# A recommender tower on one core: GpSimd's gathers for the second tile are put behind the rows that VectorE picks for the first

## The chip, the cores and the metric

The kernel runs on one core of one Trainium2 chip. The metric is device time in microseconds (us) for one execution. Engines are called as in the profile: PE is TensorE, DVE is VectorE, ACT is ScalarE, POOL is GpSimd, and SP is SyncE, which here only issues transfers.

## What is computed

The reference looks up 32 rows of 16 numbers for each of 1024 samples, runs three layers of a compressed interaction network over them, adds the dense inputs, and ends in a small perceptron:

```
e = stack([tbl_0[ids[:, 0]], ..., tbl_31[ids[:, 31]]], axis=1)      # (1024, 32, 16)
xk = e
for W in (W0, W1, W2):                                              # (32, 32, 64), (32, 64, 64), (32, 64, 64)
    xk = relu(einsum('bmd,bhd,mhk->bkd', e, xk, W))
    outs.append(sum(xk, axis=2))
h = concat([concat(outs, axis=1), dense_ctx], axis=1)               # (1024, 208)
y = relu(relu(h @ W_top1 + b_top1) @ W_top2 + b_top2) @ W_top3      # (1024, 1)
```

Everything is in 32-bit floats.

## The kernel before

**Tiles and blocks.** The 1024 samples are eight tiles of 128. A tile is cut into two halves of eight of the 16 embedding columns; such a half is called a block, so there are blocks 0 to 15. In a block, layer 0 takes two pairs and layers 1 and 2 take eight pairs each. A pair is one product of 128 x 2048 elements, made by DVE into `z_dve` (line 483, five buffers) or by POOL into `z_pool` (line 439, three buffers), and eight matmuls of 128 x 512 with which PE sums it up over the partitions (`pair`, line 878). ACT spreads PE's result back over the partitions as the factor of the next layer: for DVE's products into PSUM (`xq`, lines 637 and 645), for POOL's into `xs` (line 637). POOL makes one product of each layer in block 0, and two of layer 1 and one of layer 2 in each later block. POOL also makes the small product `z_extra` of layer 0 (line 445).

**Embedding rows.** The rows of tile 0 come in two ways. Nineteen small tables are loaded whole by SP, in six batches (`BATCHES`, line 21), and the rows are picked out of them on the chip: PE multiplies a one-hot matrix with each table (line 929), DVE masks (line 562) and reduces (line 572); the last reduction of each batch raises the semaphore `rows_picked`, which reaches 6 with the last batch. The other thirteen tables of tile 0, and all 32 of each later tile, are read by POOL with one indirect DMA a table (`gather`, line 422), which fetches 128 rows of 64 bytes. The first 16 gathers of a tile raise the semaphore `gathered[0]` and the other 16 raise `gathered[1]`.

**POOL's order.** POOL's program is written out by hand and runs in order: constants, thirteen gathers of tile 0, the first eighteen of tile 1 (`gather_later(0, GATHER_FIRST)`, line 458), then waits for `w_summed` and `mlp_ordered` (buffers that it will write over), and then for each block: the wait for `xs`, its product or products of layer 1, some gathers, `extra`, some gathers, the wait for the next `xs`, its product of layer 2, and some gathers. The counts stand in `gathers(b)` (line 70): 9, 1 and 12 in block 0; 12, 2 and 8 in block 1.

**Who needs tile 1 early.** PE transposes the first half of tile 1's rows (`transpose_half(1, 0)`, lines 962 and 1055) in block 0, after the third pair of layer 1; it waits there for sixteen landed gathers of tile 1. The second half's transposes come after the seventh pair of layer 2 of block 0 (line 1072). ACT copies the transposed rows (line 731) and writes them to memory, from where SP loads them for the next blocks.

**After the last pick.** When `rows_picked` is 6, DVE copies tile 0's first half (line 595), makes some small masks and the layer 0 weights (lines 597 to 610), and makes the very first layer 0 product in another layout straight from the rows (lines 618 and 622, both inputs in SBUF). PE transposes that (line 954), ACT copies it into `z_dve` (line 709), and PE runs layer 0 of block 0.

The lines that a sentence doesn't tell:

```
gather_later(0, GATHER_FIRST)                       # 458, GATHER_FIRST = 18
pool.wait_ge(w_summed, 2)                           # 459
pool.wait_ge(mlp_ordered, 3)                        # 460
...
for i, (v, j) in enumerate(l1_order(blk(t, k))):    # 1052, PE, layer 1
    cin_pair(1, t, k, v, j, i)
    if k == 0 and i == 2 and first_tile:
        transpose_half(1, 0)                        # waits for gathered[0] >= 16 * 16
```

Of the kernel before, what the change touches and what calls it, by code (L numbers as in the profile page):

```python
# [20 lines left out]
BATCHES = ((17, 20, 21, 23), (18, 19, 22), (2, 3, 4), (7, 8, 9), (10, 13, 26), (28, 29, 30))  # L21
# [14 lines left out]
def cin_tower(nc, dense_t, ids, tables, w0, w1, w2, wt1, bt1, wt2, bt2, wt3, out):  # L36
# [25 lines left out]
    def pool_l1(b):  # L62

        return (3,) if b == 0 else (0, 1)

    def pool_l2(b):

        return (3,)

    def gathers(b):  # L70

        return (9, 1, 12) if b == 0 else (12, 2, 8) if b == 1 else (12, 2, 2)
# [77 lines left out]
    with ExitStack() as ctx:  # L150
# [6 lines left out]
        def sem(name):  # L157
            return ctx.enter_context(nc.semaphore(name))
# [95 lines left out]
        rows_picked = sem("rows_picked")  # L254
# [57 lines left out]
        def x0b_ready(t, s, j):  # L312

            first = 2 * 4 * 16 if s == 0 else 4 * 16
            return x0b_in[s][j // 2], 4 * 16 * t + first
# [104 lines left out]
        @block.gpsimd  # L420
        def _(pool):
            def gather(rows, t, f, done):
                nc.gpsimd.indirect_dma_start(  # L423
                    out=rows[:, D * f:D * f + D], out_offset=None, in_=tables[f],
                    in_offset=bass.IndirectOffsetOnAxis(ap=ids_all[:, t, f:f + 1], axis=0)).then_inc(done, 16)

            def gather_later(i0, i1):
                for i in range(i0, min(i1, (TILES - 1) * M)):
                    t, f = 1 + i // M, i % M
                    if f % HM == 0 and t > 1:  # L430
                        pool.wait_ge(emb_transposed, GRP * (t - 1) + HG * (f // HM + 1))
                    gather(emb, t, f, gathered[f // HM])

            def multiply(l, b, j):
                pool.wait_ge(*x0b_ready(b // 2, b % 2, j))
                n = zp_before[l, b, j]
                if n >= ZP_SLOTS:
                    pool.wait_ge(zp_used, n + 1 - ZP_SLOTS)
                nc.gpsimd.tensor_tensor(z_pool[:, n % ZP_SLOTS, :, :], x0b[b % 2][:, 2 * j:2 * j + 2, :],  # L439
                                        xs[:, :].unsqueeze(1).broadcast_to([P, 2, N]), ALU.mult).then_inc(zp_made, 1)  # L440

            def extra(b):
                pool.wait_ge(ext_in, 32 * b)
                pool.wait_ge(ze_used, b)
                nc.gpsimd.tensor_tensor(z_extra[:, :], x0_lo[:, :], x0_hi[:, :], ALU.mult).then_inc(ze_made, 1)  # L445

            nc.gpsimd.memset(ident[:, :], 0.0).then_inc(ident_zeroed, 1)
            pool.wait_ge(ident_zeroed, 1)
            nc.gpsimd.affine_select(out=ident[:, :], in_=ident[:, :], compare_op=ALU.not_equal, fill=1.0, base=0,
                                    pattern=[[-1, P]], channel_multiplier=1).then_inc(ident_ready, 1)  # L450
            nc.gpsimd.iota(line_no_i[:, :], pattern=[[0, 1]], base=0, channel_multiplier=1).then_inc(numbers_made, 1)
            nc.gpsimd.iota(row_no_i[:, :], pattern=[[1, 10]], base=0, channel_multiplier=0).then_inc(numbers_made, 1)
            pool.wait_ge(ids_in, 16)
            for g in GROUPS:
                for f in range(M // GRP * g, M // GRP * g + M // GRP):
                    if f not in rows_in:
                        gather(emb0, 0, f, gathered0[g])
            gather_later(0, GATHER_FIRST)
            pool.wait_ge(w_summed, 2)
            pool.wait_ge(mlp_ordered, 3)  # L460
            g = GATHER_FIRST
            for b in range(BLOCKS):
                n1, n2, n3 = gathers(b)
                pool.wait_ge(xs_x1_ready, b + 1)
                for j in pool_l1(b):
                    multiply(1, b, j)
                gather_later(g, g + n1)
                if b < LAST:
                    extra(b + 1)
                gather_later(g + n1, g + n1 + n2)  # L470
                pool.wait_ge(xs_x2_ready, b + 1)
                for j in pool_l2(b):
                    multiply(2, b, j)
                gather_later(g + n1 + n2, g + n1 + n2 + n3)
                g += n1 + n2 + n3
# [665 lines left out]
```

## Time and profile before

| what | value |
|---|---|
| time, median of 3 runs | 667.72 us (665.8 to 668.26) |
| the profiled execution: its time | 669.12 us |
| the profiled execution: its span in the trace | 667.3 us |
| PE busy | 608.0 us, 91% of the span |
| DVE busy | 569.8 us, 85% |
| POOL busy | 454.4 us, 68% |
| ACT busy | 357.9 us, 54% |
| mean granted TensorE clock | 0.972 |
| DMA | 119.82 MB, mean 180 GB/s |

The profile is of one execution. Its span runs from the first instruction to the last; the time of the same execution is 1.8 us longer than that, and 1.4 us above the median of the three runs. In the rows below, a time is counted from the start of the span. A line of the timeline is an instruction or a run of like instructions: start, duration, engine, line of the kernel, operation, what is written from what, how many, and in brackets how long the engine had been idle before it and what ended the idle time.

### The profile page before, as it was taken

What the parts mean: (1) busy time and instruction counts of PE and PEld (TensorE: products, weight loads), DVE (VectorE), ACT (ScalarE), POOL (GpSimd) and SP (SyncE); (2) the same over time, 40 slices, a digit from 0 to 9 for tenths busy, and PEclk for the clock granted to TensorE, in tenths of its full rate; (3) what the DMA queues carried; (4) which work ended last, traced back from release to release, by engine and by line L of the source; (5) the groups of instructions that cost most, each with busy time, mean ns of one, the idle gap of its engine ahead of it and who ended that gap; (6) DMA issues with size and microseconds to landing.
All of it is one profiled execution on the core that took longest, in us unless ns stands there. A gap on an engine that the chain in (4) does not pass through costs nothing. (4 is left out here: it accounts for less than half of the span.)

```text
span 667.3 us, 9152 instructions
## 1 busy us (share of the span) xinstructions
PE 608.0 (91%) x3172; PEld 247.9 (37%) x3172; DVE 569.8 (85%) x336; ACT 357.9 (54%) x669; POOL 454.4 (68%) x307
## 2 busy tenths in 40 slices
PE   3499849979999999799999999999999999999978
PEld 3342313314343343434333343434443443434324
DVE  5759974986989899878989999898989898999963
ACT  0084921816647392655737393837647382929251
POOL 6786887787869784886969777787878080615220
PEclk9699978979999999899999999999999999999999
DMA  7899679697595969688495979779795969492000
GB/s 178 201 232 280 143 222 214 187 209 186 151 214 179 208 192 217 187 198 222 126 226 167 212 201 206 219 168 212 196 246 143 201 202 212 170 202 50 1 0 1
DMA packets 60175, 119.82 MB, mean 180 GB/s; under 512 B 15271, under 2 KB 33734, under 8 KB 60054
## 3 DMA queue, kind: packets, MB, share of 16 engines
q1 hardware_dynamic: 41798, 111.02, 66.5%
q10 hardware_dynamic: 10768, 6.53, 3.8%
q0 software_dynamic: 7584, 1.96, 3.5%
q8 instruction: 13, 0.21, 0.1%
q14 instruction: 12, 0.10, 0.1%
HBM read 115.27 MB, written 5.25 MB: 181 GB/s over the span
## 5 line engine op out<-in xcount | busy, mean ns | idle before, releaser
L483 DVE TENSOR_TENSOR z_dve<-xq,x0b 128x2048 f32<-128x2048 f32 x209 | 464.5, 2283 | 73.5 <-ACT xq L637 38.2
L878 PE MATMUL acc<-z_dve,w_cin 128*64 128x512 f32 x1672 | 378.9, 597 | 12.0 <-DVE z_dve L483 11.9
L439 POOL TENSOR_TENSOR z_pool<-x0b,xs 128x2048 f32<-128x2048 f32 x47 | 213.5, 4557 | 114.9 <-ACT xs L637 113.5
L423 POOL DMA_INDIRECT emb<-in_tbl_dram,ids_all x224 | 220.7, 985 | 70.4 <-issue 67.4
L878 PEld LDWEIGHTS acc<-z_dve,w_cin 128*64 128x64 f32 x1672 | 121.9, 137 | 237.3 <-issue 187.1
L645 ACT ACTIVATE xq<-acc 32x512 f32<-32x512 f32 x256 | 144.4, 564 | 3.4
L637 ACT ACTIVATE xq<-acc 64x512 f32<-64x512 f32 x128 | 73.0, 570 | 122.0 <-DVE z_dve L483 61.9
L878 PE MATMUL acc<-z_pool,w_cin 128*64 128x512 f32 x376 | 93.2, 630 | 13.7 <-POOL z_pool L439 13.7
L637 ACT ACTIVATE xs<-acc 64x512 f32<-64x512 f32 x128 | 75.8, 592 | 8.6 <-POOL z_pool L439 6.2
L483 DVE TENSOR_TENSOR z_dve<-xq,x_rot 128x2048 f32<-128x2048 f32 x30 | 67.2, 2281 | 0.0
L878 PE MATMUL acc<-z_dve,w_sym 128*64 128x512 f32 x256 | 58.0, 593 | 0.2 <-DVE z_dve L483 0.2
L878 PEld LDWEIGHTS acc<-z_pool,w_cin 128*64 128x64 f32 x376 | 27.4, 142 | 69.0 <-issue 58.8
L689 ACT COPY xq<-x_rep 128x512 f32<-128x512 f32 x30 | 16.6, 586 | 59.3 <-DVE z_dve L483 59.3
L878 PEld LDWEIGHTS acc<-z_dve,w_sym 128*64 128x64 f32 x256 | 18.2, 137 | 36.9 <-issue 35.5
L731 ACT COPY emb_t<-psm 128x256 f32<-128x256 f32 x14 | 5.2, 370 | 40.2 <-PE psm L966 40.2
L893 PE MATMUL acc<-z_extra,w_extra 128*64 128x128 f32 x256 | 16.8, 274 | 5.4 <-POOL z_extra L445 5.4
L893 PEld LDWEIGHTS acc<-z_extra,w_extra 128*64 128x64 f32 x256 | 14.9, 137 | 15.1 <-issue 8.0
L929 PE MATMUL acc<-x_rot,z_dve 125*128 125x128 f32 (+1 forms) x38 | 9.1, 400 | 10.3 <-DMA x_rot<-in_tbl_dram 10.3
L423 POOL DMA_INDIRECT x0b<-in_tbl_dram,ids_all x13 | 12.5, 959 | 5.5 <-issue 3.7
L995 PE MATMUL psm<-h,wt_s 128*128 128x128 f32 x112 | 15.9, 301 | 0.0
L758 ACT COPY y_row<-psm 1x128 f32<-1x128 f32 x8 | 2.0, 255 | 25.2 <-PE psm L1002 24.7
L995 PEld LDWEIGHTS psm<-h,wt_s 128*128 128x128 f32 x112 | 14.6, 211 | 1.9 <-issue 1.9
(97 smaller groups left out, 225.9 us busy)
## 6 DMA issues: line engine op xcount, KB each, us to landing
x0b<-x0t SPq DMA_DIRECT2D x120, 512.0 KB, 8.7
x_rot<-x0t SPq DMA_DIRECT2D x60, 512.0 KB, 7.6
x_rep<-x0t SPq DMA_DIRECT2D x15, 512.0 KB, 5.2
x0b<-x0t SPq DMA_DIRECT2D x16, 256.0 KB, 7.7
emb<-in_tbl_dram,ids_all POOLq DMA_INDIRECT x224
x0t<-emb_t ACTq DMA_DIRECT2D x28, 128.0 KB, 2.3
w_cin<-in_L_rec_W_dram SPq DMA_DIRECT2D x16, 64.0 KB
x_lo<-x0t SPq DMA_DIRECT2D x15, 64.0 KB
```

The source lines that it names most:

```text
L423: nc.gpsimd.indirect_dma_start(out=rows[:, D * f:D * f + D], out_offset=None, in_=tables[f], in_offset=bass.IndirectOffsetOnAxis(ap=ids_al ...
L439: nc.gpsimd.tensor_tensor(z_pool[:, n % ZP_SLOTS, :, :], x0b[b % 2][:, 2 * j:2 * j + 2, :], xs[:, :].unsqueeze(1).broadcast_to([P, 2, N]), ...
L483: nc.vector.tensor_tensor(z_dve[:, base % Z_SLOTS, :, :], in0.unsqueeze(1).broadcast_to([P, 2, N]), in1, ALU.mult).then_inc(z_made, 1)
L637: ins = nc.scalar.activation(out_tile[K * half:K * half + K, NH * side:NH * side + NH], acc[l][K * side:K * side + K, :], ACT.Relu)
L645: ins = nc.scalar.activation(out_tile[Q * r:Q * r + Q, NH * side:NH * side + NH], acc[l][row:row + Q, :], ACT.Relu)
L689: ins = nc.scalar.copy(bank(k - 1, 2)[:, NH * side:NH * side + NH], x0_rep[:, NH * side:NH * side + NH])
L731: nc.scalar.copy(emb_t[:, HG * h:HG * h + HG, :], psm[:, HALF:2 * HALF].rearrange("p (g b) -> p g b", g=HG)).then_inc(emb_copied, 1)
L758: nc.scalar.copy(y_row[0:1, :], psm[0:1, 0:P]).then_inc(y_copied, 1)
L878: ins = nc.tensor.matmul(acc[l][K * side:K * side + K, :], weights[c], z[:, c, NH * side:NH * side + NH], start=start and c == 0, stop=sto ...
L893: ins = nc.tensor.matmul(acc[0][K * side:K * side + K, NE * e:NE * e + NE], w_extra[:, EXTRA // 2 * side + e, :], z_extra[:, :], start=Fal ...
L929: ins = nc.tensor.matmul(acc[i % 3][:, col:col + rows_in[f] * D], hot[i][:, P * n:P * n + P], small[f], start=True, stop=True)
L995: ins = nc.tensor.matmul(psm[:, P * jc:P * jc + P], wt2_s[:, c, jc, :], h1[:, c, :], start=c == 0, stop=c == JC1 - 1)
```

## The change

One wait is added to POOL's program, between the thirteen gathers of tile 0 and the eighteen of tile 1. `len(BATCHES)` is 6, so the wait ends when DVE has reduced the last batch of rows of tile 0.

```
@@ -455,6 +455,7 @@
                 for f in range(M // GRP * g, M // GRP * g + M // GRP):
                     if f not in rows_in:
                         gather(emb0, 0, f, gathered0[g])
+            pool.wait_ge(rows_picked, len(BATCHES))
             gather_later(0, GATHER_FIRST)
             pool.wait_ge(w_summed, 2)
             pool.wait_ge(mlp_ordered, 3)
```

## Rows read from the trace of the kernel before

**Rows 1.** The page, part 1: busy time of each engine, share of the span, instructions.
```profile
PE 608.0 (91%) x3172; PEld 247.9 (37%) x3172; DVE 569.8 (85%) x336; ACT 357.9 (54%) x669; POOL 454.4 (68%) x307
```

**Rows 2.** The timeline of POOL from 19 to 91 us.
```profile
19.88 0.94 POOL L423 DMA_INDIRECT emb<-in_tbl_dram,ids_all  x1 [0.30 <-issue]
...
28.61 1.04 POOL L423 DMA_INDIRECT emb<-in_tbl_dram,ids_all  x1 [0.30 <-issue]
29.96 0.95 POOL L423 DMA_INDIRECT emb<-in_tbl_dram,ids_all  x1 [0.30 <-issue]
31.21 8.55 POOL L423 DMA_INDIRECT emb<-in_tbl_dram,ids_all  x1 [0.30 <-issue]
40.07 0.94 POOL L423 DMA_INDIRECT emb<-in_tbl_dram,ids_all  x1 [0.30 <-issue]
...
46.31 0.94 POOL L423 DMA_INDIRECT emb<-in_tbl_dram,ids_all  x1 [0.30 <-issue]
...
48.80 0.94 POOL L423 DMA_INDIRECT emb<-in_tbl_dram,ids_all  x1 [0.31 <-issue]
53.67 4.56 POOL L439 TENSOR_TENSOR z_pool<-x0b,xs 128x2048 f32<-128x2048 f32 x1 [3.92 <-ACT xs L637]
58.38 0.99 POOL L423 DMA_INDIRECT emb<-in_tbl_dram,ids_all  x1 [0.15 <-issue]
...
71.01 4.55 POOL L439 TENSOR_TENSOR z_pool<-x0b,xs 128x2048 f32<-128x2048 f32 x1
...
90.46 8.98 POOL L439 TENSOR_TENSOR z_pool<-x0b,xs 128x2048 f32<-128x2048 f32 x2
```

**Rows 3.** The timeline of DVE from 24 to 39 us.
```profile
24.03 0.93 DVE L562 SCALAR_TENSOR_TENSOR z_dve<-row_no,row_of,acc 128x160 f32<-128x160 f32 x3 [4.32 <-PE acc L929]
...
26.58 1.83 DVE L572 TENSOR_REDUCE x0b<-z_dve 128x16 f32<-128x160 f32 x6
28.55 0.29 DVE L595 COPY x0b<-x0b 128x256 f32<-128x256 f32 x1
...
30.24 0.69 DVE L610 TENSOR_TENSOR w_extra<-w_ex,extra_mask 128x512 f32<-128x512 f32 x1
30.84 7.90 DVE L618 TENSOR_TENSOR x0b<-x0b 128x512 f32<-128x512 f32 x8
```

**Rows 4.** The timeline of PE from 55 to 103 us.
```profile
55.09 0.44 PE L966 MATMUL psm<-ident,emb 128*128 128x128 f32 x2
...
63.30 1.89 PE L878 MATMUL acc<-z_dve,w_cin 128*64 128x512 f32 x8
65.02 3.60 PE L878 MATMUL acc<-z_dve,w_sym 128*64 128x512 f32 x16
...
95.13 3.68 PE L878 MATMUL acc<-z_pool,w_cin 128*64 128x512 f32 x8 [8.78 <-POOL z_pool L439]
99.49 3.68 PE L878 MATMUL acc<-z_pool,w_cin 128*64 128x512 f32 x8 [0.68 <-POOL z_pool L439]
```

**Rows 5.** The timeline of ACT from 65 to 70 us.
```profile
65.24 2.31 ACT L637 ACTIVATE xq<-acc 64x512 f32<-64x512 f32 x4 [9.22 <-PE acc L878]
67.58 2.40 ACT L637 ACTIVATE xs<-acc 64x512 f32<-64x512 f32 x4
```

**Rows 6.** DMA issues, 3 to 20 us: POOL's gathers of tile 0, us to landing.
```profile
x0b<-in_tbl_dram,ids_all POOLq DMA_INDIRECT x13, 4.3
```

**Rows 7.** DMA queues, POOL's queue: 55.3 to 65 us, then 55.3 to 66 us.
```profile
q0 software_dynamic: 9, 0.00, 0.3%
...
q0 software_dynamic: 32, 0.01, 0.6%
```

**Rows 8.** Stretches of time for PE: length, busy, PEclk, DMA share, GB/s.
```profile
91.00:95.00 4.00, 0.00 (x0) 0.50 0.97 304
...
104.00:105.00 1.00, 1.00 (x6) 0.71 1.03 209
```

**Rows 9.** The page, part 3: POOL's queue over the whole span.
```profile
q0 software_dynamic: 7584, 1.96, 3.5%
```

More of the change, by code:

```diff
@@ L457, in _ @@
                         gather(emb0, 0, f, gathered0[g])
+            pool.wait_ge(rows_picked, len(BATCHES))
             gather_later(0, GATHER_FIRST)
```

## The prediction

> **What bounds the kernel now.** I read the page's busy times first. PE is busy for 91% of the span and DVE for 85% [rows 1]: in the long run PE sets the pace, and a delay that reaches PE is not made good later, since every other engine's work is released by PE's results. So the question is only what the added wait does before PE's steady state begins, and I went on to the timelines of the first 105 us, engine by engine.
>
> POOL's timeline [rows 2] shows the eighteen gathers of tile 1. They start at 19.88, one every 1.25 us, and seven have been issued by the time DVE reduces its last rows, at 26.58 + 1.83 = 28.41 us [rows 3]. The tenth takes 8.55 us instead of 0.94, and it is the one that starts at 31.21, just after DVE's eight products of line 618 began at 30.84; they end at 38.74, and the gather ends at 39.76. The eighth also took 0.10 more than its neighbours, under the copy of line 595. The eighteenth ends at 48.80 + 0.94 = 49.74. Then POOL is idle for 3.92 us until ACT has spread `xs`. **That idle time is all the slack POOL has.** Behind it come the product at 53.67, nine gathers, `z_extra` and one gather, the product at 71.01 without any idle time, twelve gathers, and two products at 90.46, again without idle time.
>
> PE's timeline [rows 4] shows what depends on this: at 95.13 PE has been idle for 8.78 us, waiting for the first of these two products. From 53.67 to 95.13 it is POOL, not PE, that sets the time, and from 95.13 PE sets it. Lateness of POOL's product at 71.01 therefore goes one to one into the end.
>
> ACT's rows [rows 5] give the other input of that product: its factor `xs` is spread from 67.58 to 69.98, after PE's layer 1 of block 0 ended at 65.02 [rows 4]. It is ready 1.03 us before POOL takes it.
>
> **The change, part by part.** Nothing is removed. One wait is added, and what queues behind it on POOL is the eighteen gathers (eighteen DMAs on POOL's queue), then all the rest of POOL's program. No transfer of SP or ACT is moved.
>
> *The wait itself.* It ends at 28.41 plus the hop of a semaphore, so the first gather of tile 1 starts at about 28.5 to 28.6, in the place of the eighth, at 28.61. From there the timetable is the one of now: the second goes at 29.96, the third at 31.21 and is caught by line 618 until 39.76, the fourth goes at 40.07. So the whole row of gathers is late by seven places: 7 x 1.25 = 8.74 us. The sixteenth starts at 46.31 + 8.74 = 55.05, and the eighteenth ends at 58.48.
>
> Here a rule is to be weighed. The copy of line 595 and line 618 held a gather, yet the gather of 29.96 took only 0.95 us though DVE's line 610, which has two SBUF inputs, ran under it from 30.24 to 30.93 [rows 2, 3]. The Trainium skill (GPSIMD Engine Reference, "Key points") says that GpSimd shares its SBUF interfaces with VectorE and contends with instructions in a two-port mode or with two SBUF inputs. By that rule, read strictly, line 610 should hold the second gather as well, and pass it straight on to line 618. The row shows that an overlap late in a gather doesn't hold it. I go by the row; the rule's case is a rival below.
>
> *POOL's path.* 58.48 replaces 53.67 as the start of POOL's first product: + 4.81 us (8.74 less the slack of 3.93). If nothing else were late, the product of 71.01 would start at 75.82.
>
> *PE's path.* PE transposes the first half of tile 1 at 55.09 [rows 4] and needs sixteen landed gathers. A gather lands well after it is issued, and two rows bound by how much. The thirteen of tile 0 took 4.3 us (median) [rows 6]. For the stretch in question there is a count: POOL's queue moved 7584 packets for 237 gathers [rows 9], 32 each; after the gather of 58.38, 9 packets had moved by 65 us and exactly 32 by 66 us [rows 7]. So that gather landed 6.6 to 7.6 us after its issue, behind the loads of SP. I take 7.0, since the sixteenth would be issued at 55.05 in the same stretch. It lands at about 62.05, and **PE stands still from 55.09 to 62.05**, where it doesn't wait today.
>
> After that PE has the transposes (0.37 us to the next pair) and five pairs of layer 1 to do, at 65.02 - 63.30 = 1.72 us each, 8.97 us in all; DVE's products for them are ready, as its five buffers let it run ahead. That ends at 71.0. But the clock comes on top. After 8.78 us of idle PE was granted 0.50, that is 1.2 GHz [rows 8], and a pair took 3.68 us instead of 1.89 [rows 4]; working without a break from 99.49, it got the other level, 2.4 GHz, back at about 104.6 (the mean of that microsecond is 0.71). A stand of 7 us should do the same. Taking 5.1 us of work at half speed costs 2.55 us. The bounds: nothing, if the clock stays up, and 4.7 us, half of the whole 95.13 to 104.6. Layer 1 then ends at 73.6 instead of 65.02, + 8.6 us.
>
> *Where the paths meet.* ACT's `xs` is ready at 69.98 + 8.6 = 78.6. POOL would be there at 75.8. The later one decides: POOL's second product starts at 78.6 instead of 71.01, **+ 7.6 us**. Behind it nothing is idle on POOL until the products of 90.46, so PE's start at 95.13 is late by the same. DVE's and ACT's work in between is late by no more than 8.6 us, and PE's wait of 8.78 us takes that in. SP's loads for tile 1 follow PE's transposes and move with them.
>
> *Gains.* DVE was idle for 4.32 us before 24.03, waiting through PE for a table load [rows 3]. Three gathers of tile 1 (19.88, 21.12, 22.37) no longer share the DMA engines with it. POOL's whole queue takes 3.5% of the DMA engines' time over the span for 237 gathers [rows 9]: 0.035 x 667.3 / 237 = 0.10 us of each engine for a gather, so the estimate for three is 0.3 us at most. Bounds: 0 and 4.32. I take nothing.
>
> **Sum.** 669.1 + 7.6 = 676.7 us against the profiled execution's own time. That execution stands 1.4 us above the median of 667.7, so against the median it is 675.3 us, 1.1% slower.
>
> **The rivals.**
>
> *A, only POOL's path counts.* If the gathers land within 4.3 us, the sixteenth is there at 59.4; without a fall of the clock layer 1 ends at 59.4 + 8.97 = 68.3, + 3.3, `xs` is ready at 73.3, and POOL at 75.8 decides: + 4.8, 672.5 us. For it speaks the median of tile 0's gathers; against it the packet count in the full stretch. The same comes out by a rule of the Trainium skill (DMA: Bandwidth & Descriptors, "Anatomy of one DMA"): an estimate by its fit for a transfer of 8 KB is 2.0 us. The trace contradicts that fit here with its 6.6 to 7.6 us. With landing at 7.0 but a clock that stays up, `xs` is ready at 76.0: + 5.0, 672.7. Together 0.20.
>
> *B, the second gather is caught too* (the strict rule above, or a slower hop of the semaphore), or landing takes 2 us longer, or the clock stays low longer. One place fewer before 39.76 is + 1.25 on both paths, 676.6; with the others up to 679. Chance 0.15.
>
> *C, faster: the long gather is the queue's own backlog.* If the 8.55 us were POOL's queue being full from the gathers before and not DVE's line 618, an empty queue at 28.5 would run through: the eighteenth ends at 28.5 + 18 x 1.25 = 51.0, before 53.67, and the sixteenth lands at about 54.3, before 55.09. The wait would cost nothing. The same backlog would then be what holds the tables, and up to 4.3 us come back at 24.03: 663.4 us. It beats no change where more than 3.3 us come back. Against it: the gather ends 1.0 us after line 618, which is a coincidence if the queue is the cause, and POOL's queue uses a few per cent of the engines. Chance 0.04.
>
> *D, no difference.* The backlog without the gain, a wait that is already met (rows 2 and 3 speak against it, 19.88 is before 28.41), or slack late in the kernel that takes most of it back: 667 to 671 us. Chance 0.08.
>
> **How the numbers follow.** A measurement of this kernel can tell about 0.5%, 3.3 us, from no change. Forecast 0.53 (its own range 673.5 to 677.0), A 0.20, B 0.15, C 0.04, D 0.08. Slower by over 0.5% holds 0.88, within 0.5% 0.08, faster 0.04. The range runs from 671.5, below A with 1 us for the spread of the runs, to 678.5, which takes in most of B.
>
> **What would show it.** In the changed trace: POOL idle from 19.6 to about 28.5; one gather of about 8.5 us that ends near 39.8, and it is the third; POOL's first product near 58.5 with no idle time before it; PE idle for some 7 us before line 966; the clock at 0.50 from about 60 to 67; the product of 71.01 at about 78.6, waiting for ACT, and PE's start of 95.13 at about 102.7. If the first product starts near 53.7, C or D holds. If PE waits under 5 us before line 966, or the second product starts at 75.8 with no wait, it is A. If DVE's start at 24.03 moves by more than 0.5 us, the gain was mis-sized.

## The result, and the profile after

The changed kernel takes 677.81 us (median of 8 runs, 676.22 to 679.78); beside it the kernel before took 668.51 us (8 runs). The ratio is 1.0145, 95% interval 1.0126 to 1.0165: 1.45% slower, which is 9.3 us (8.4 to 11.0).

The profiled execution took 675.91 us, with a span of 674.1, and so is 1.9 us faster than the median of its kernel, while that of before was slightly slower than its median. The two traces therefore differ by 6.8 us only; why that is less than the 9.3 us of the medians is taken up under "From there to the end" below. Lines of the code from 458 on are one higher after the change.

The timeline of POOL after the change; the rows that answer to [rows 2]:

```profile
18.62 0.94 POOL L423 DMA_INDIRECT x0b<-in_tbl_dram,ids_all  x1 [0.30 <-issue]
28.84 0.97 POOL L423 DMA_INDIRECT emb<-in_tbl_dram,ids_all  x1 [9.28 <-DVE x0b L573]
30.12 0.94 POOL L423 DMA_INDIRECT emb<-in_tbl_dram,ids_all  x1 [0.30 <-issue]
31.37 8.52 POOL L423 DMA_INDIRECT emb<-in_tbl_dram,ids_all  x1 [0.30 <-issue]
40.19 0.94 POOL L423 DMA_INDIRECT emb<-in_tbl_dram,ids_all  x1 [0.30 <-issue]
...
55.17 0.94 POOL L423 DMA_INDIRECT emb<-in_tbl_dram,ids_all  x1 [0.30 <-issue]
...
57.67 0.94 POOL L423 DMA_INDIRECT emb<-in_tbl_dram,ids_all  x1 [0.30 <-issue]
58.62 4.53 POOL L439 TENSOR_TENSOR z_pool<-x0b,xs 128x2048 f32<-128x2048 f32 x1
...
79.54 4.55 POOL L439 TENSOR_TENSOR z_pool<-x0b,xs 128x2048 f32<-128x2048 f32 x1 [3.63 <-ACT xs L638]
...
98.95 8.99 POOL L439 TENSOR_TENSOR z_pool<-x0b,xs 128x2048 f32<-128x2048 f32 x2
```

POOL waits 9.28 us for DVE's last reduction. Two gathers pass and the third is held for 8.52 us, where before it was the tenth. The sixteenth goes at 55.17, the first product at 58.62 with no idle time before it. The second product, which followed a gather without a gap before, now waits 3.63 us for ACT's `xs`: the later of the two paths is PE's.

The timeline of DVE, the rows that answer to [rows 3]:

```profile
24.18 0.93 DVE L563 SCALAR_TENSOR_TENSOR z_dve<-row_no,row_of,acc 128x160 f32<-128x160 f32 x3 [4.14 <-PE acc L930]
...
26.73 1.83 DVE L573 TENSOR_REDUCE x0b<-z_dve 128x16 f32<-128x160 f32 x6
...
30.39 0.68 DVE L611 TENSOR_TENSOR w_extra<-w_ex,extra_mask 128x512 f32<-128x512 f32 x1
31.00 7.86 DVE L619 TENSOR_TENSOR x0b<-x0b 128x512 f32<-128x512 f32 x8
```

DVE is where it was to 0.2 us: the last rows are reduced at 28.56, and the eight products run from 31.00 to 38.86, over the start of the third gather.

The timeline of PE, the rows that answer to [rows 4]:

```profile
54.41 1.94 PE L879 MATMUL acc<-z_dve,w_cin 128*64 128x512 f32 x8 [0.99 <-DVE z_dve L484]
63.96 0.69 PE L967 MATMUL psm<-ident,emb 128*128 128x128 f32 x2 [7.61 <-DMA emb<-in_tbl_dram,ids_all]
64.58 6.66 PE L879 MATMUL acc<-z_dve,w_cin 128*64 128x512 f32 x24
...
74.50 3.60 PE L879 MATMUL acc<-z_dve,w_sym 128*64 128x512 f32 x16
...
103.63 3.68 PE L879 MATMUL acc<-z_pool,w_cin 128*64 128x512 f32 x8 [7.79 <-POOL z_pool L439]
108.00 3.68 PE L879 MATMUL acc<-z_pool,w_cin 128*64 128x512 f32 x8 [0.69 <-POOL z_pool L439]
```

PE stands still for 7.61 us before the transposes. It resumes at 63.96, where 62.05 was forecast: 8.8 us after the sixteenth gather's issue. PE is through with layer 1 at 74.50, where it was at 65.02 before, and PE's start of 95.13 has become 103.63, + 8.5 us.

Stretches of time for PE (length, busy, granted clock, DMA share, GB/s), as in [rows 8]:

```profile
56.00:60.00 4.00, 0.35 (x2) 1.00 1.10 248
61.00:67.00 6.00, 3.04 (x8) 0.50 1.04 212
68.00:72.00 4.00, 4.00 (x22) 1.00 1.05 219
```

PE was granted 2.4 GHz until after it had been idle for some 4 us, then 1.2 GHz, and 2.4 GHz again after it had worked for about 3 us. That is this execution; other profiles of kernels with the wait, further down, have the slow stretch longer.

### The profile page after: what moved, and what is told of

The parts are those of the page before. It is cut to its first block and busy times, and to the rows that moved or that the text cites. A ratio compares the mean times of both kernels' runs of the same rounds, so it can differ in the third digit from the quotient of the medians.

```text
span 674.1 us, 9152 instructions
## 1 busy us (share of the span) xinstructions
PE 608.3 (90%) x3172; PEld 248.8 (37%) x3172; DVE 570.0 (85%) x336; ACT 357.9 (53%) x669; POOL 454.4 (67%) x307
## 5 line engine op out<-in xcount | busy, mean ns | idle before, releaser
L638 ACT ACTIVATE xs<-acc 64x512 f32<-64x512 f32 x128 | 75.8, 592 | 7.8 <-POOL z_pool L439 5.2
L930 PE MATMUL acc<-x_rot,z_dve 125*128 125x128 f32 (+1 forms) x38 | 9.1, 398 | 10.5 <-DMA x_rot<-in_tbl_dram 10.5
L967 PE MATMUL psm<-ident,emb 128*128 128x128 f32 x28 | 6.4, 311 | 11.8 <-DMA emb<-in_tbl_dram,ids_all 7.6
```

What stands on the lines that cost most here:

```text
L638: ins = nc.scalar.activation(out_tile[K * half:K * half + K, NH * side:NH * side + NH], acc[l][K * side:K * side + K, :], ACT.Relu)
L930: ins = nc.tensor.matmul(acc[i % 3][:, col:col + rows_in[f] * D], hot[i][:, P * n:P * n + P], small[f], start=True, stop=True)
L967: nc.tensor.transpose(psm[:, HALF + P * g:HALF + P * g + P], emb[:, c:c + P], ident[:, :]).then_inc(emb_transposed, 1)
```

## The experiments

The theory is that of the prediction: two paths are made later by the wait, PE's (it stands still for tile 1's gathers, and its clock falls) and POOL's (its first product follows the late gathers), and they meet at POOL's second product. The rivals are POOL's path alone, and a loss through the DMA engines that the wait's two paths don't explain.

### Take PE's wait away, with the added wait left in

The transposes of tile 1's first half, and ACT's copy of them, go from layer 1 to layer 2 of block 0:

```
@@ -780,5 +780,3 @@
                     last = is_last(t, k)
-                    if k == 0 and first_tile:
-                        move_half(1, 0)
-                    elif k == 0 and not last_tile:
+                    if k == 0 and not first_tile and not last_tile:
                         move_half(t + 1, 1)
@@ -787,2 +785,4 @@
                     x2_swp(t, k)
+                    if k == 0 and first_tile:
+                        move_half(1, 0)
                     if not last:
@@ -1054,4 +1054,2 @@
                         cin_pair(1, t, k, v, j, i)
-                        if k == 0 and i == 2 and first_tile:
-                            transpose_half(1, 0)
                         if k == 0 and i == 6 and not first_tile and not last_tile:
@@ -1070,2 +1068,4 @@
                         cin_pair(2, t, k, v, j, i)
+                        if i == 2 and k == 0 and first_tile:
+                            transpose_half(1, 0)
                         if i == 6 and k == 0 and first_tile:
```

> The added wait stays; PE's transposes of tile 1's first half, and ACT's copy of them, go from layer 1 to layer 2 of block 0 (before the fourth pair). Two paths (mine): PE no longer stands still for the gathers, so only POOL's path is left: POOL's first product at 58.6 as with the wait, its second at 75.8 with no idle time before it, 4.8 us over the kernel before. Rival, POOL's path alone was always the cause: nothing changes against the changed kernel, about 9 us over before. Rival, the moved gathers slow SP's loads of x0b and DVE waits for those: over 6 us stay.

The control has the same edit without the added wait:

> The control: the kernel before, with the same later transposes and no wait. All theories: within 1 us of the kernel before, since neither PE nor ACT waited for anything at the transposes.

Measured: with the wait 1.0071 of the kernel before (1.0048 to 1.0093), that is 4.7 us (3.2 to 6.2); the control 1.0007 (0.9993 to 1.0021). The timeline of POOL with the wait:

```profile
59.31 4.57 POOL L439 TENSOR_TENSOR z_pool<-x0b,xs 128x2048 f32<-128x2048 f32 x1
...
75.66 0.99 POOL L423 DMA_INDIRECT emb<-in_tbl_dram,ids_all  x1 [0.16 <-issue]
76.67 4.54 POOL L439 TENSOR_TENSOR z_pool<-x0b,xs 128x2048 f32<-128x2048 f32 x1
```

The second product follows a gather without idle time again. It starts at 76.67 and not at 75.8, because DVE picked the last rows later in this execution and the first gather went at 29.52, not 28.84. By the medians, POOL's path alone is worth 4.7 us, as the 4.81 of the prediction had it, and PE's place in the order is worth the other half of the loss. That POOL's path was the whole cause is refuted: 3.2 to 6.2 us lies below the 8.4 to 11.0 of the change.

### Land the gathers earlier: hold SP's loads

SP's eight loads for block 1 were issued at 48 to 55 us before, and at 47 to 56 us in the changed kernel. Here they wait for PE's transposes:

```
@@ -386,2 +386,3 @@
                             sp.wait_ge(ze_used, 1)
+                            sp.wait_ge(emb_transposed, GRP + HG)
                         for half in range(2):
```

> The changed kernel, and SP's eight loads of x0b for block 1 (4 MB, issued at 48 to 55 us) wait until PE has transposed tile 1's first half. If tile 1's gathers land late because these loads fill the DMA engines: the sixteenth lands within 5 us of its issue, PE stands still for 3 to 4 us, the clock stays up, and POOL's path is left: + 5 us over the run without the wait. If landing has nothing to do with SP's loads: PE resumes at 64 as in the changed kernel, + 9 us.

> The control: the kernel before with SP's eight loads held back in the same way, 7 us later than now. The loads are needed in block 1 only, from 84 us on: within 1 us of the kernel before.

Measured: with the wait 1.0069 (1.0049 to 1.0089), 4.6 us; the control without it 0.9999 (0.9985 to 1.0013). The timelines of POOL and then PE, with the wait and the loads held (lines of this kernel are one higher still):

```profile
54.97 0.94 POOL L424 DMA_INDIRECT emb<-in_tbl_dram,ids_all  x1 [0.30 <-issue]
...
74.73 0.99 POOL L424 DMA_INDIRECT emb<-in_tbl_dram,ids_all  x1 [0.16 <-issue]
75.74 4.54 POOL L440 TENSOR_TENSOR z_pool<-x0b,xs 128x2048 f32<-128x2048 f32 x1
```
```profile
53.15 1.94 PE L880 MATMUL acc<-z_dve,w_cin 128*64 128x512 f32 x8 [0.26 <-DVE z_dve L485]
58.07 0.44 PE L968 MATMUL psm<-ident,emb 128*128 128x128 f32 x2 [2.98 <-DMA emb<-in_tbl_dram,ids_all]
```

The sixteenth gather is issued at 54.97, practically when it was in the changed kernel, and PE resumes at 58.07 instead of 63.96. It takes 3.1 us from issue to PE, not 8.8. The loads of SP make the gathers land late, and PE's path is that lateness: without it the second product starts at 75.74, where the prediction had POOL at 75.8, and the rest of the loss is POOL's path again. One part of what was expected did not come: PE still stood for 2.98 us, and its clock did not stay up. It was granted 0.77 in the stretch from 58 to 59 us and 0.50 from 59 to 61, so that it took 68.77 - 58.07 = 10.7 us to the end of layer 1. That is 3.75 us later than before, less than POOL's 4.8, and so doesn't show in the time. Two different edits that take the later of the two paths away leave the same 4.6 to 4.7 us.

### Let the gathers start earlier

The wait asks for four batches instead of six:

```
@@ -457,3 +457,3 @@
                         gather(emb0, 0, f, gathered0[g])
-            pool.wait_ge(rows_picked, len(BATCHES))
+            pool.wait_ge(rows_picked, 4)
             gather_later(0, GATHER_FIRST)
```

> The wait asks for four batches of rows instead of six, which DVE had done at 25.9 us. Two paths: four gathers pass before DVE's line 618 and the fifth is held, so all are two places (2.5 us) earlier than with the full wait: the sixteenth goes at 52.6, lands at 60, PE stands still for 4.5 us. + 2.9 us over before if the clock stays up, + 5.2 if it falls. POOL's path alone: + 2.3 us.

Measured: 1.0102 (1.008 to 1.0124), 6.8 us; more than the upper figure of 5.2. POOL, then PE:

```profile
26.37 0.94 POOL L423 DMA_INDIRECT emb<-in_tbl_dram,ids_all  x1 [6.81 <-DVE x0b L573]
...
31.42 1.51 POOL L423 DMA_INDIRECT emb<-in_tbl_dram,ids_all  x1 [0.30 <-issue]
33.23 6.73 POOL L423 DMA_INDIRECT emb<-in_tbl_dram,ids_all  x1 [0.30 <-issue]
...
51.50 0.95 POOL L423 DMA_INDIRECT emb<-in_tbl_dram,ids_all  x1 [0.30 <-issue]
...
54.96 4.54 POOL L439 TENSOR_TENSOR z_pool<-x0b,xs 128x2048 f32<-128x2048 f32 x1
...
79.41 4.56 POOL L439 TENSOR_TENSOR z_pool<-x0b,xs 128x2048 f32<-128x2048 f32 x1 [7.14 <-ACT xs L638]
```
```profile
62.69 0.69 PE L967 MATMUL psm<-ident,emb 128*128 128x128 f32 x2 [6.95 <-DMA emb<-in_tbl_dram,ids_all]
```

POOL was three places earlier (first product at 54.96 and not 58.62; one gather slipped through under DVE's products in 1.51 us and the next was held). But PE resumed at 62.69, only 1.3 us earlier than in the profile of the changed kernel, though the sixteenth gather (of 51.50) went out 3.7 us earlier: 11.2 us from issue to PE. That was my miss: I had taken the landing as the issue plus a constant. And the clock was low for longer: from 62.69 to the end of layer 1 at 74.38 it took 11.7 us, where the changed kernel took 10.5. In this execution POOL's path didn't decide: it was nearly restored (7.14 us of idle time before the second product), and the second product started at 79.41 all the same. The two profiles can't be set against each other to the microsecond, though. This one is 1.6 us slower than the median of its kernel and that of the changed kernel 1.9 us faster than its own; by the medians, four batches are worth 2.5 us.

### Sixteen gathers ahead of the first product

```
@@ -16,3 +16,3 @@
 
-GATHER_FIRST = 18
+GATHER_FIRST = 16
 
@@ -71,3 +71,3 @@
 
-        return (9, 1, 12) if b == 0 else (12, 2, 8) if b == 1 else (12, 2, 2)
+        return (9, 3, 12) if b == 0 else (12, 2, 8) if b == 1 else (12, 2, 2)
 
```

> The changed kernel with 16 instead of 18 gathers ahead of POOL's first product; the two others come behind z_extra, ahead of POOL's second product. Two paths: the sixteenth gather of tile 1 lands when it did, POOL's first product starts 2.5 us earlier (56.1), and its second still waits for ACT at 79.5, after an idle time of 3.6 us that takes the two gathers in: no difference from the changed kernel, within 1 us. POOL's path alone decides: the count ahead of the second product is the same, so no difference either in the end, but then that product would start with no idle time before it.

Measured: 1.0153 (1.0127 to 1.0178), the same as the change. The first product came at 56.31, the second waited for ACT, so POOL's slack was there as expected. POOL and PE:

```profile
55.35 0.94 POOL L423 DMA_INDIRECT emb<-in_tbl_dram,ids_all  x1 [0.30 <-issue]
56.31 4.53 POOL L439 TENSOR_TENSOR z_pool<-x0b,xs 128x2048 f32<-128x2048 f32 x1
...
81.58 4.56 POOL L439 TENSOR_TENSOR z_pool<-x0b,xs 128x2048 f32<-128x2048 f32 x1 [5.48 <-ACT xs L638]
```
```profile
65.67 0.69 PE L967 MATMUL psm<-ident,emb 128*128 128x128 f32 x2 [10.06 <-DMA emb<-in_tbl_dram,ids_all]
```

Here PE stood still for 10.06 us, and the sixteenth gather, the last one before the product, needed 10.3 us from its issue to PE. Up to that gather POOL's program is that of the changed kernel, and so it is in the run with seven calls of idle matmuls below, where the same gather, issued at 55.56, needed 9.7 us. So the landing in this stretch varies by more than 1 us between executions, and with four batches counted in it was 8.8 to 11.2 us, not 7.0.

### The clock

PE gets idle matmuls ahead of the transposes, to keep its clock up:

```
@@ -1055,2 +1055,3 @@
                         if k == 0 and i == 2 and first_tile:
+                            keep_warm(14)
                             transpose_half(1, 0)
```

> The changed kernel with 14 idle matmuls of 128 x 512 (6.0 us at 0.43) put on PE before it waits for tile 1's gathers. Two paths with the clock's part: the granted clock stays 1.00 through layer 1 of block 0, which ends 1.6 us earlier than in the changed kernel (3.2 us at half speed between 63.96 and 67.21 in its profile); 1.6 to 2.5 us faster than the changed kernel. If POOL's path decides, or the clock is of no account: no difference, 0 to 0.5 us slower.

Measured: 1.0146 (1.0124 to 1.0167), no gain. The edit did not do what was meant: the trace has two matmuls for each of the 14 calls, and 28 of them last longer than the gathers.

```profile
55.24 12.28 PE L1045 MATMUL psm<-emb_t,ident 128*128 128x512 f32 x28
67.36 0.38 PE L967 MATMUL psm<-ident,emb 128*128 128x128 f32 x2
...
76.31 3.60 PE L879 MATMUL acc<-z_dve,w_sym 128*64 128x512 f32 x16
```

It still prices the clock. At 2.4 GHz throughout, PE takes 76.31 - 67.36 = 8.95 us from the transposes to the end of layer 1 (the prediction said 8.97); in the profile of the changed kernel it takes 74.50 - 63.96 = 10.54. The fall of the clock costs 1.6 us of the PE path there, not 2.55. But that is one execution: the same stretch took 10.7 us with SP's loads held, 10.9 with sixteen ahead (76.54 - 65.67) and 11.7 with four batches, so the cost was 1.6 to 2.7 us. The second try has `keep_warm(7)` in the place of `keep_warm(14)`:

> As the run with the idle matmuls, but with half of them: a call makes two matmuls of 0.43 us, so 7 calls last 6.1 us and end before the sixteenth gather lands. The clock has a part: the granted clock stays 1.00, from the transposes to the end of layer 1 it takes 9.0 us and not 10.5, and the kernel is 1.5 to 2.5 us faster than the changed one (+ 7 us over before). The clock of no account: the same as the changed kernel, + 9.

Measured: 1.0109 (1.0088 to 1.0129), 7.3 us. That is on the expected side, but the interval touches that of the change, and the trace doesn't carry the reason that I gave: the matmuls ended at 61.9, PE was idle for another 3.36 us, and it was granted 1.00 up to 65 us but 0.51 in the stretch from 65 to 68 us, once it had resumed.

```profile
55.61 6.28 PE L1045 MATMUL psm<-emb_t,ident 128*128 128x512 f32 x14
65.24 0.69 PE L967 MATMUL psm<-ident,emb 128*128 128x128 f32 x2 [3.36 <-DMA emb<-in_tbl_dram,ids_all]
```

In this profile, from the transposes to the end of layer 1 it was 10.5 us as in the changed kernel. Whether idle matmuls give the 1.6 us back stays open.

### Use POOL's path in the other direction, and take both paths away

If POOL sets the time from 53.67 to 95.13, moving gathers into its idle 3.92 us must make the kernel before faster. There is no wait in this one:

```
@@ -16,3 +16,3 @@
 
-GATHER_FIRST = 18
+GATHER_FIRST = 21
 
@@ -71,3 +71,3 @@
 
-        return (9, 1, 12) if b == 0 else (12, 2, 8) if b == 1 else (12, 2, 2)
+        return (9, 0, 10) if b == 0 else (12, 2, 8) if b == 1 else (12, 2, 2)
 
```

> No wait. Twenty-one gathers of tile 1 ahead of POOL's first product instead of 18 (they end at 53.5, before its 53.67), none between z_extra and the second product, ten after it instead of twelve. If POOL's path sets PE's start at 95.13: the second product starts at 70.0, the two of block 1 at 87.0 instead of 90.5, PE is 3.5 us earlier: 664.5 us, 0.5% faster than before. If that start is not on the path to the end: no difference.

Measured: 0.9962 (0.9948 to 0.9975), 2.5 us faster than before, where 3.5 were expected. POOL, then PE:

```profile
71.30 4.55 POOL L439 TENSOR_TENSOR z_pool<-x0b,xs 128x2048 f32<-128x2048 f32 x1 [1.25 <-ACT xs L637]
...
88.26 8.99 POOL L439 TENSOR_TENSOR z_pool<-x0b,xs 128x2048 f32<-128x2048 f32 x2
```
```profile
92.92 3.68 PE L878 MATMUL acc<-z_pool,w_cin 128*64 128x512 f32 x8 [5.32 <-POOL z_pool L439]
```

The second product did not come earlier (70.0 was expected), since it now waited for ACT; what was gained are the two gathers fewer behind it, and PE's start of 95.13 came at 92.92. It has the lowest ratio of the study, and both of its bounds lie below 1. Two versions went further. The first has, against the kernel before:

```
@@ -16,3 +16,3 @@
 
-GATHER_FIRST = 18
+GATHER_FIRST = 21
 
@@ -71,3 +71,3 @@
 
-        return (9, 1, 12) if b == 0 else (12, 2, 8) if b == 1 else (12, 2, 2)
+        return {0: (9, 0, 8), 1: (12, 2, 5), 2: (13, 2, 2), 3: (14, 2, 2), 4: (14, 2, 2)}.get(b, (12, 2, 2))
 
```

> As the run with twenty-one, and in addition five of the gathers of blocks 0 and 1 go to blocks 2 to 4, where POOL was idle for 1.3 to 2.9 us before its layer 2 products. POOL's path: the two products of block 1 start at 84.5, PE 6 us earlier than before, and its waits for POOL at 138 (2.9 us) shrink: 4 to 8 us faster than before. No difference if POOL isn't on the path.

Measured: 0.9975 (0.9964 to 0.9985), 1.7 us, where 4 to 8 were expected. PE started block 1 at 90.31, but the gathers that had been put off were then missing: PE's timeline has

```profile
148.47 0.69 PE L966 MATMUL psm<-ident,emb 128*128 128x128 f32 x2 [5.67 <-DMA emb<-in_tbl_dram,ids_all]
```

The second:

```
@@ -16,3 +16,3 @@
 
-GATHER_FIRST = 18
+GATHER_FIRST = 21
 
@@ -71,3 +71,3 @@
 
-        return (9, 1, 12) if b == 0 else (12, 2, 8) if b == 1 else (12, 2, 2)
+        return (9, 0, 9) if b == 0 else (13, 2, 8) if b == 1 else (12, 2, 2)
 
@@ -386,2 +386,3 @@
                             sp.wait_ge(ze_used, 1)
+                            sp.wait_ge(emb_transposed, GRP + HG)
                         for half in range(2):
```

> No wait. As the run with twenty-one gathers ahead, with one more gather moved from block 0 (9, 0, 9) to block 1 (13, 2, 8), where POOL was idle for 1.4 us before its layer 2 product, and with SP's loads of x0b for block 1 held until tile 1's first half is transposed. POOL's path: its products of block 1 start 1.2 us earlier than with twenty-one alone, and as 62 gathers are still out by the end of block 1, PE's wait for tile 2's rows near 151 stays under 1 us: 3.5 to 4.5 us faster than before (0.993 to 0.995). If the deferred gather costs PE's transposes near 151 as in the run that spread five: no better than the 0.996 of twenty-one alone.

Measured: 0.9976 (0.9961 to 0.9991), 1.6 us, where 3.5 to 4.5 were expected; the intervals of the three versions overlap. Its profiled execution was the fastest of its runs (663.26 us; median 665.78, up to 668.06), with PE's block 1 at 91.44 and no wait for gathers near 149. Why its other runs kept less of that, I can't say from one trace.

Last, the wait with both paths relieved: the later transposes, as in the first experiment, and in the changed kernel

```
-GATHER_FIRST = 18
+GATHER_FIRST = 14
...
-        return (9, 1, 12) if b == 0 else (12, 2, 8) if b == 1 else (12, 2, 2)
+        return {0: (9, 0, 12), 1: (12, 2, 8), 2: (13, 2, 2), 3: (14, 2, 2), 4: (14, 2, 2)}.get(b, (12, 2, 2))
```

> The added wait with both paths relieved: PE's transposes of tile 1's first half moved to layer 2 as in the first run, 14 gathers ahead of POOL's first product, none between z_extra and the second, 12 after it, and the five left over in blocks 2 to 4. If the two paths are the whole cause, the wait costs nothing: within 2 us of the kernel before. If something else of the wait costs (DMA contention with x0b's first loads, tile 0's rows later): over 3 us stay.

Measured: 1.0064 (1.004 to 1.0089), 4.3 us, not within 2. The trace of PE says what the theory of two paths left out:

```profile
94.91 3.68 PE L879 MATMUL acc<-z_pool,w_cin 128*64 128x512 f32 x8 [4.05 <-POOL z_pool L439]
...
141.80 1.94 PE L879 MATMUL acc<-z_pool,w_cin 128*64 128x512 f32 x8 [0.90 <-POOL z_pool L439]
...
156.94 0.44 PE L967 MATMUL psm<-ident,emb 128*128 128x128 f32 x2 [4.62 <-DMA emb<-in_tbl_dram,ids_all]
```

The last of these lines was, in the kernel before:

```profile
154.50 0.44 PE L966 MATMUL psm<-ident,emb 128*128 128x128 f32 x2
```

PE starts block 1 at 94.91, against 95.13 before: up to there the wait costs nothing, as the two paths say. But five gathers have gone from blocks 0 and 1 to blocks 2 to 4, so 57 are out by the end of block 1 instead of 62, and PE's transposes of tile 2's second half wait 4.62 us where PE waited for nothing before. Its clock falls behind that wait (0.50 in the stretch from 158 to 160 us), and its matmuls on `z_extra` come at 164.21, against 160.07 before: 4.1 us, about all of the measured loss. The version above that spread five gathers had the same 57 and no added wait, and it waited for 5.67 us at the same place. So this loss is the price of spreading the gathers, which made room for the wait; it had moved, and was not gone.

## Why the prediction was right, and where a size was off

**The time.** The forecast's sum was + 7.6 us (675.3 us; its own range was 673.5 to 677.0), and + 9.3 was measured, 677.81 us. That lies in the range of rival B (676.6 to 679), and one of the conditions that B named, a landing 2 us longer, is what happened. So the mechanism was that of the forecast and the size was that of B. Two errors also cancel in part in the profile: PE resumed 1.9 us later than forecast, and the clock cost 1.0 us less.

**The bound of the kernel before.** Right. POOL sets the time from 53.67 to 95.13: the version with twenty-one gathers gained by shortening that stretch, and the two that only took PE's path away still lost 4.6 to 4.7 us.

**The timetable of the gathers.** Right to 0.3 us: first gather at 28.84 (said 28.5 to 28.6), the third held until 39.89, the sixteenth at 55.17 (55.05), the first product at 58.62 (58.48). An empty queue was held for 8.52 us exactly as the full one had been, and the hold ended 1.0 us after DVE's line 619 (31.00 + 7.86 = 38.86). That refutes rival C: the queue's backlog is not the cause. That DVE's products are is argued from their times, and no run takes them away; but where they ran earlier or later, the hold's end moved with them: 39.57 in the run with SP's loads held and no wait, where the products ended at 38.54, and 40.73 in the last version without the wait, where they ended at 39.71, again 1.0 us apart. It isn't fixed which gather is held; with four batches, and in three more profiles, one passed under DVE's products in about 1.5 us. The second gather ran under line 611 (30.39 to 31.07) and took 0.94 us, so the strict reading of the shared SBUF interface in the Trainium skill (GPSIMD Engine Reference, "Key points") didn't apply to it, as the row of before had it. It isn't always so: with twenty-one gathers the one under that product took 1.16 us.

**POOL's path, + 4.81 us.** Right: 4.7 us with PE's path removed in one way, 4.6 in the other.

**PE's path: the landing.** The mechanism was right, this term was too small. I took 7.0 us from issue to landing, from the gather of 58.38 [rows 7], and the runs showed 8.8 in the changed kernel, 9.7 with seven calls of idle matmuls, 10.3 with sixteen ahead, 11.2 with four batches, all in the same stretch, and 3.1 with SP's loads held. PE resumed at 63.96 and 65.67, not 62.05. The count of packets was fair for the gather that it was taken from, but the same number was taken for one that was issued 3.2 us earlier, while SP was still issuing its eight loads (47 to 56 us), and there it did not hold.

**PE's path: the clock, + 2.55 us.** Right in kind. It was 1.6 us in this profile, less than forecast, and up to 2.7 in those of other kernels with the wait.

**Where the paths meet.** PE's is the later one: 3.63 us of idle time before the second product (2.8 were forecast), 79.54 (78.6), + 8.5 us there (7.6).

**From there to the end.** It was said to go one to one, and up to 103.63 it does. Later the two profiled executions differ by their clocks. The first 0.75 us of the 8.5 goes in block 1, where the clock stayed low until about 104.6 before, 9.5 us after PE's start at 95.13, and until about 111.6 after, 7.9 us after the start at 103.63. The product that PE took at 138.15 before comes at 145.91, + 7.8. Near this next start of POOL's products PE was granted half speed in both, but not in the same place; stretches of time of before, then of after:

```profile
139.00:145.00 6.00, 4.69 (x12) 0.50 1.02 216
```
```profile
146.00:149.00 3.00, 3.00 (x8) 0.50 1.00 214
149.00:152.00 3.00, 2.04 (x10) 0.98 1.04 213
```

Before, the second of these products fell in the slow stretch (3.36 us for its eight matmuls at 142.63); after, it started at 150.38 at full speed (1.94 us). That takes the difference of the two traces from 7.8 to 6.3 us: five pairs start at 152.15 instead of 145.82. Such differences are a matter of one execution; the medians differ by 9.3 us. Of these, 4.7 are POOL's path, and the rest, 4.6, is what PE's later path adds (3.8 in this profile, from the 75.74 of the run with SP's loads held to 79.54, and 5.8 with sixteen ahead, to 81.58).

**Gains, taken as nothing.** None is to be seen, though a gain of the estimated 0.3 us would not show, since the first gather behind the wait went between 28.63 and 29.52 in the seven profiles with the full wait: DVE's idle time before the late batches was 4.14 us (4.32 before, [rows 3]), and the rows were picked at 28.56 (28.41).

## What to carry to other kernels

A wait on an in-order queue is paid by everything behind it, so count how many items pass before the next blockage on either side of it and carry the number of places through: here seven places of 1.25 us against 3.9 us of slack. Look also for whoever waits for the data and not for the issuing engine; their path may be the longer one, and the time from issue to landing must be taken from the very moment at which the late transfer now lies. A gather put off for one consumer can come back at the next one, as in both versions that spread five of them.

## What the runs showed that I had not expected

- A small gather's time from issue to its reader was 3.1 us with SP's eight loads of 512 KB held back and 8.8 us with them in their place, in the same stretch of the kernel; three other kernels with the loads in place had 9.7 to 11.2.
- Earlier issue helps less than its own size there: with the gather issued 3.7 us earlier PE resumed 1.3 us earlier in the two profiles, and the medians differ by 2.5 us.
- A gather can slip through while DVE's SBUF products run back to back (1.51 us instead of 0.94), and the next one is then held for 6.7 us; in two other profiles two more shared the rest of the hold.
- With 6.28 us of idle matmuls and then 3.36 us of idle time, PE was granted 2.4 GHz while it was idle and 1.2 GHz once it had resumed.
